# A two-layer graph network on one core: second buffers for the last node tiles, shorter lags of the node stage, and the second layer's first indices loaded ahead of the barrier

## The chip, the cores and the metric

The kernel runs on one core of a Trainium2 chip. The metric is the device time of one execution in microseconds; the profile's span is the part of it between the first and the last recorded instruction.

## The reference

Two layers over a graph of 12,500 nodes and 212,500 edges (each drawn edge in both directions, and one loop at each node), sorted by their `dst`. The first layer multiplies each node by one of eight matrices, by the type of the edge, and sums the messages at the edge's other end; the second passes node and edge attributes through a two-stage MLP with group norms, takes the mean at `dst` and passes it with the node through a second MLP. Both are added to their input and layer-normed:

```python
x_transformed = jnp.einsum('ni,rio->rno', x, weight)
out = jax.ops.segment_sum(x_transformed[edge_type, col], row, num_segments=N) + bias
x = _layernorm(x + out)
...
se = jnp.concatenate([x[row], edge_attr], axis=1)
h = relu(group_norm(se @ W1a + b1a, gn1a_w, gn1a_b))
h = relu(group_norm(h @ W1b + b1b, gn1b_w, gn1b_b))
agg = segment_sum(h, col) / maximum(cnt, 1.0)[:, None]
g = relu(group_norm(concatenate([x, agg], axis=1) @ W2a + b2a, gn2a_w, gn2a_b))
x = _layernorm(x + g @ W2b + b2b)
```

## The kernel before

The nodes stand in 98 tiles of 128, the edges in 1664 groups of 128; four groups are a **quad** (`QT = 4`), of which there are 416 (`Q`). The program has four phases with an all-engine barrier between them: `phase_tables` (the eight products of every node, and the index tables), `phase_edges0`, `phase_edges1` and `phase_nodes2` (the node part of the second layer). Each phase has one instruction stream for each engine, written out by hand, and the streams meet in semaphores only. Every edge phase has a branch for sorted keys that fit in windows (`windowed`, the one that runs here) and another for keys that do not.

`phase_edges0` is the first layer. It works through the quads in a software pipeline: `pipeline` gives each engine the steps 0, 1, 2, ..., and a stage with lag L works at step s on quad s - L. The steps between the ends are a hardware loop of four steps (`DEEP = 4`); those of the start and the end are written out. In a step GpSimd issues the quad's four gathers of products into `vals` (L742), by the indices `y_idx` that ScalarE has copied (L879). TensorE multiplies the edge attributes (L612) and then the gathered rows by one-hot matrices (L840). VectorE makes these one-hots (`picks`, L777) and those of the second layer (`hot`, L782, L786), and adds the sums into `acc` (L795), two quads behind. SyncE loads the attributes (L601) and stores their products (`edge_a`, L605) and the one-hots of two quads (L704).

Beside it runs the **node stage**: since the edges are sorted, tile i of `acc` is complete once a number of quads are summed, and every fourth step takes one tile on. A tile passes through `copy_node` (ScalarE, L624), `centre_node` (TensorE, L630), `square_node` (ScalarE, L636), `sum_squares` (VectorE, L642), `root` (ScalarE, L648), `scale_node` (VectorE, L652 and L657, writes `x1`), `save_x1` (SyncE, L661), `turn_node` (TensorE transpose, L667), `keep_turned` (ScalarE, L673, writes `xT`), `multiply_node` (TensorE, L680 for the bias and L681), `keep_node_products` (ScalarE, L687, writes `xa`) and `save_node_products` (SyncE, L691 and L692). The tables `xa` and `ux` that the last one writes are what the second layer reads. The lags that place these steps are in one line:

```python
NODE = DEEP * (COVER + 1)
SQUARE, VAR, SCALE, SAVE_X1, KEEP_T, KEEP_A, SAVE_A = NODE + 3, NODE + 4, NODE + 5, NODE + 8, NODE + 10, NODE + 15, NODE + 17
```

with `COVER = 10`. Tile i is copied and centred at step 44 + 4i, so tile 93 at step 416, the first one without a quad; tiles 93 to 97, and the later stages of some before them, are taken in written-out steps behind the loop, called the drain here. `x1`, `xT` and `xa` have one buffer each: the scaling waits for the transpose and the store of the tile before, the copy of `xT` for the multiply of the tile before, the copy of `xa` for both stores of the tile before. Behind the last step SyncE waits for all stores; then comes the barrier.

`phase_edges1` is the edge part of the second layer. SyncE loads the indices of quad q (`xa_idx`, L991) and, a step later, the edge products (L996); GpSimd waits for the indices and gathers four times 128 rows of `xa` (L1040); VectorE adds the two (L1193), and the MLP follows on all engines.

Of the kernel before, what the change touches and what calls it, by code (L numbers as in the profile page):

```python
# [35 lines left out]
P = 128  # L36
C = 128
R = 8
H = 256
# [7 lines left out]
QT = 4  # L47
QE = QT * P
T = 1664
Q = T // QT  # L50
# [22 lines left out]
DEEP = 4  # L73
# [27 lines left out]
def had(q, n):  # L101

    return q - n >= 0 if isinstance(q, int) else True
# [68 lines left out]
Y_TILES = N // P  # L172
# [365 lines left out]
def phase_edges0(nc, k):  # L538
# [4 lines left out]
    SQUARE, VAR, SCALE, SAVE_X1, KEEP_T, KEEP_A, SAVE_A = NODE + 3, NODE + 4, NODE + 5, NODE + 8, NODE + 10, NODE + 15, NODE + 17  # L543
    with ExitStack() as ctx:
# [16 lines left out]
        node, square, x1, xT = (sb(f"e0_{n}", [P, P], FP32) for n in ("node", "square", "x1", "xT"))  # L561
        xa = sb("e0_xa", [P, 2, H], FP32)
# [24 lines left out]
        x1_ready, turned, xT_ready, xa_ready, xa_kept, x1_out, xa_out = (  # L587
            sem(f"e0_{n}") for n in ("x1", "turned", "xT", "xa_ready", "xa_kept", "x1_out", "xa_out"))
# [61 lines left out]
        def scale_node(dve, i):  # L650
            dve.wait_ge(sd_ready, i + 1)
            nc.vector.reciprocal(rs[:], sd[:]).then_inc(reciprocal, 1)  # L652
            dve.wait_ge(reciprocal, i + 1)
            if had(i, 1):
                dve.wait_ge(turned, i)
                dve.wait_ge(x1_out, i * 16)
            nc.vector.tensor_scalar(x1[:], ps_s, rs[:, 0:1], None, ALU.mult).then_inc(x1_ready, 1)  # L657

        def save_x1(sp, i):
            sp.wait_ge(x1_ready, i + 1)  # L660
            sp.dma_start(k.x1[bass.ds(i * P, P), :], x1[:]).then_inc(x1_out, 16)  # L661

        def turn_node(pe, i):
            pe.wait_ge(x1_ready, i + 1)
            if had(i, 1):
                pe.wait_ge(xT_ready, i)
            nc.tensor.transpose(ps_t, x1[:], k.eye[:]).then_inc(turned, 1)  # L667

        def keep_turned(act, i):
            act.wait_ge(turned, i + 1)  # L670
            if had(i, 1):
                act.wait_ge(xa_ready, i)
            nc.scalar.copy(xT[:], ps_t).then_inc(xT_ready, 1)  # L673

        def multiply_node(pe, i):
            pe.wait_ge(xT_ready, i + 1)
            if had(i, 1):
                pe.wait_ge(xa_kept, i)
            both = ps_xa[:].rearrange("p l h -> p (l h)")
            nc.tensor.matmul(both, k.ones3[:], k.a_rows[:].rearrange("i l h -> i (l h)"), start=True, stop=False)  # L680
            nc.tensor.matmul(both, xT[:], k.wa_x[:].rearrange("p l h -> p (l h)"), start=False, stop=True).then_inc(xa_ready, 1)  # L681

        def keep_node_products(act, i):
            act.wait_ge(xa_ready, i + 1)
            if had(i, 1):
                act.wait_ge(xa_out, i * 32)
            nc.scalar.copy(xa[:], ps_xa[:]).then_inc(xa_kept, 1)  # L687

        def save_node_products(sp, i):
            sp.wait_ge(xa_kept, i + 1)  # L690
            sp.dma_start(k.xa[bass.ds(i * P, P), :], xa[:, 0, :]).then_inc(xa_out, 16)  # L691
            sp.dma_start(k.ux[bass.ds(i * P, P), :], xa[:, 1, :]).then_inc(xa_out, 16)  # L692

        def sync_steps(sp, windowed):
# [35 lines left out]
            sp.wait_ge(x1_out, 16 * Y_TILES)  # L730
            sp.wait_ge(xa_out, 32 * Y_TILES)
# [208 lines left out]
def phase_edges1(nc, k):  # L940
# [3 lines left out]
    with ExitStack() as ctx:  # L944
# [3 lines left out]
        xa_idx = sb("e1_xa_idx", [P, DEEP, QT], I32)  # L948
# [27 lines left out]
        idx_in = [sem(f"e1_idx_in{i}") for i in range(DEEP)]  # L976
# [468 lines left out]
def build(nc, k):  # L1445
# [8 lines left out]
    with ExitStack() as ctx:  # L1454
# [22 lines left out]
        k.issued = ctx.enter_context(nc.semaphore("issued"))  # L1477
        with ExitStack() as first_layer:
# [52 lines left out]
```

## Time and profile before

| | us |
|---|---|
| median of 3 runs | 4848.6 |
| lowest and highest of them | 4844.33, 4861.3 |
| the profiled execution, its own time | 4846.15 |
| its span | 4844.4 |
| busy: TensorE, VectorE, GpSimd, ScalarE | 4256.2, 3651.7, 3364.4, 2735.8 |

The profile is of one execution. In its rows a time is the start from the beginning of the span, then the duration, the engine (PE is TensorE, DVE is VectorE, ACT is ScalarE, POOL is GpSimd, SPq the DMA queue that SyncE feeds), the line, the operation, output and inputs, and in brackets the idle time of the engine just before it and what ended that. The end of a matmul is modelled. The first layer's loop lies between about 340 and 2433 us of the span, the second layer's edges between about 2477 and 4660.

### The profile page before, as it was taken

To read this page: it belongs to the slowest core of one execution; us is meant where nothing else is said; L and a number is where in the kernel's file an instruction comes from. 1 tells how busy PE (TensorE), PEld (TensorE's weight loads), DVE (VectorE), ACT (ScalarE), POOL (GpSimd) and SP (SyncE) were. 2 spreads that over 40 slices of the span, in tenths; PEclk is the share of its full clock that TensorE was granted. 3 is DMA by queue.
4 is the path that set the end of the run, shared out by engine and by line. 5 is a ranking of instruction groups with operands and counts; after the bars stand their busy time and mean duration, and the time that the engine had idled before them with its cause. 6 is when DMAs were issued, how large, how long until landed. Compare 5 with 4: busy or idle time off the path is not lost. (4 is left out here: it accounts for less than half of the span.)

```text
span 4844.4 us, 101283 instructions
## 1 busy us (share of the span) xinstructions
PE 4256.2 (88%) x26221; PEld 3484.1 (72%) x26221; DVE 3651.7 (75%) x5781; ACT 2735.8 (56%) x5198; POOL 3364.4 (69%) x3523
## 2 busy tenths in 40 slices
PE   6767788888888888888859999999999999999977
PEld 3336666666666666666648998999999999999966
DVE  8864455555555555555559999999999999999979
ACT  3332222222222222222248898889988899888955
POOL 3727777777777777777747777777777777777700
PEclk8879999999999999999979999999999999999999
DMA  5457777777777777777758888888888888788844
GB/s 209 171 208 256 242 259 261 261 261 262 264 256 262 265 261 263 262 261 262 259 190 243 245 244 242 246 245 246 243 244 245 244 246 244 242 247 244 245 155 150
DMA packets 524671, 1169.11 MB, mean 241 GB/s; under 512 B 152433, under 2 KB 208754, under 8 KB 523826
## 3 DMA queue, kind: packets, MB, share of 16 engines
q1 hardware_dynamic: 388898, 833.50, 50.9%
q0 software_dynamic: 134688, 328.18, 24.1%
q10 hardware_dynamic: 1008, 6.54, 0.3%
q8 instruction: 33, 0.54, 0.0%
q14 instruction: 44, 0.36, 0.0%
HBM read 767.99 MB, written 399.82 MB: 241 GB/s over the span
## 5 line engine op out<-in xcount | busy, mean ns | idle before, releaser
L1040 POOL DMA_INDIRECT e_xa<-xa_table,e_xa_idx x1664 | 1631.6, 981 | 550.1 <-issue 474.3
L742 POOL DMA_INDIRECT e_vals<-y_table,e_y_idx x1664 | 1582.7, 951 | 525.3 <-issue 461.7
L840 PE MATMUL e_ps_span<-e_picks,e_vals 128*128 128x256 f32 x3328 | 839.2, 396 | 361.4 <-DMA e_vals<-y_table,e_y_idx 329.6
L619 ACT COPY e_edge_a<-e_ps_a 128x1024 f32<-128x1024 f32 x416 | 420.9, 1012 | 1253.4 <-PE e_ps_a L612 1249.0
L840 PEld LDWEIGHTS e_ps_span<-e_picks,e_vals 128*128 128x128 f32 x3328 | 608.9, 192 | 583.2 <-issue 374.5
L612 PE MATMUL e_ps_a<-w1a_e,e_ea 128*128 128x256 f32 x3328 | 792.8, 381 | 15.5 <-DMA e_ea<-in_ea_T 15.5
L612 PEld LDWEIGHTS e_ps_a<-w1a_e,e_ea 128*128 128x128 f32 x3328 | 623.4, 192 | 140.2 <-issue 43.9
L795 DVE TENSOR_TENSOR acc<-e_ps_span,acc 128x256 f32 x832 | 353.6, 425 | 450.9 <-PE e_ps_span L840 203.6
L1080 PE MATMUL e_psB<-w1b_c,e_hT 128*128 128x128 f32 x3328 | 686.4, 288 | 0.0
L1081 PE MATMUL e_psB<-w1b_c,e_hT 128*128 128x128 f32 x3328 | 643.9, 275 | 0.0
L1130 ACT ACTIVATE e_hT<-e_psT,gn1a 128x512 f32<-128x512 f32 x832 | 635.5, 764 | 3.5 <-PE e_psT L1055 3.5
L782 DVE TENSOR_TENSOR e_hot<-e_ps_iota,rel 128x320 f32<-128x320 f32 x416 | 202.2, 486 | 545.6 <-DMA hot<-e_hot 545.6
L1080 PEld LDWEIGHTS e_psB<-w1b_c,e_hT 128*128 128x128 f32 x3328 | 503.3, 191 | 94.7 <-issue 94.7
L1193 DVE TENSOR_TENSOR e_a<-e_edge_a,e_xa 128x1024 f32<-128x1024 f32 x416 | 505.9, 1216 | 25.0 <-DMA e_xa<-xa_table,e_xa_idx 18.4
L777 DVE TENSOR_TENSOR e_picks<-e_ps_iota,src_rel 128x1024 f32<-128x1024 f32 x416 | 506.3, 1217 | 7.6
L1081 PEld LDWEIGHTS e_psB<-w1b_c,e_hT 128*128 128x128 f32 x3328 | 505.8, 192 | 0.0
L1186 DVE TENSOR_REDUCE e_ss_a<-e_sq_a 128x32 f32<-128x1024 f32 x416 | 503.0, 1209 | 0.0
L1214 DVE TENSOR_TENSOR e_norm_a<-e_a,e_rs_a 128x1024 f32<-128x1024 f32 x416 | 502.4, 1208 | 0.1
L1055 PE MATMUL e_psT<-eye,e_norm_a 128*128 128x128 f32 x3328 | 450.3, 278 | 40.3 <-DVE e_norm_a L1214 39.6
L1118 ACT ACTIVATE e_sq_a<-e_a 128x1024 f32<-128x1024 f32 x416 | 439.9, 1057 | 24.6 <-DVE e_a L1193 24.6
L1098 PE MATMUL e_psM<-e_h,e_hot 128*80 128x129 f32 x3328 | 436.4, 273 | 0.0
L1055 PEld LDWEIGHTS e_psT<-eye,e_norm_a 128*128 128x128 f32 x3328 | 360.0, 141 | 84.3 <-DVE e_norm_a L1214 42.7
(210 smaller groups left out, 5802.4 us busy)
## 6 DMA issues: line engine op xcount, KB each, us to landing
edge_a<-e_edge_a SPq DMA_DIRECT2D x416, 512.0 KB, 4.0
e_edge_a<-edge_a SPq DMA_DIRECT2D x416, 512.0 KB
e_ea<-in_ea_T SPq DMA_DIRECT2D x416, 256.0 KB, 3.2
hot<-e_hot SPq DMA_DIRECT2D x208, 360.0 KB
e_hot<-hot SPq DMA_DIRECT2D x208, 360.0 KB
y_table<-t_y SPq DMA_DIRECT2D x98, 512.0 KB, 2.8
e_vals<-y_table,e_y_idx POOLq DMA_INDIRECT x1664
e_xa<-xa_table,e_xa_idx POOLq DMA_INDIRECT x1664
```

The lines of the kernel that those rows point to most:

```text
L612: last = nc.tensor.matmul(ps_a[:, j * H:(j + 1) * H], ea[:, slot, j * P:(j + 1) * P], k.w1a_e[:], start=True, stop=True)
L742: nc.gpsimd.indirect_dma_start(vals[:, slot, j, :], None, k.y.rearrange("n (r c) -> (n r) c", r=R), bass.IndirectOffsetOnAxis(ap=y_idx[:, ...
L777: nc.vector.tensor_tensor(picks[:, slot], ps_iota[:, 0:SPAN].unsqueeze(1).broadcast_to((P, QT, SPAN)), spread(k.src_rel[:, bass.ds(q * QT, ...
L840: last = nc.tensor.matmul(ps_span[:, slot % RING, half * SPAN:(half + 1) * SPAN], vals[:, slot, j, :], picks[:, slot, j, :], start=j % PAI ...
L1040: nc.gpsimd.indirect_dma_start(xa[:, s, j, :], None, k.xa, bass.IndirectOffsetOnAxis(ap=xa_idx[:, s, j:j + 1], axis=0)).then_inc(gathered[ ...
L1055: last = nc.tensor.transpose(psT[:, half, j, :], norm_a[:, s, j * H + half * P:j * H + (half + 1) * P], k.eye[:])
L1080: nc.tensor.matmul(psB[:, s, j, :], hT[:, s, 0, j, :], k.w1b_c[:, 0, :], start=False, stop=False)
L1081: last = nc.tensor.matmul(psB[:, s, j, :], hT[:, s, 1, j, :], k.w1b_c[:, 1, :], start=False, stop=j == QT - 1)
L1130: nc.scalar.activation(flat(hT[:, s, half]), flat(psT[:, half]), ACT.Relu, bias=k.gn1a[:, 1, half:half + 1], scale=k.gn1a[:, 0, half:half ...
L1186: nc.vector.tensor_reduce(ss_a[:, s, :], groups(sq_a[:, s, :], QT * G), AX.X, ALU.add).then_inc(S["ss_a"], 1)
L1193: nc.vector.tensor_tensor(a[:, s, :], edge_a[:, s, :], xa[:, s].rearrange("p j h -> p (j h)"), ALU.add).then_inc(S["a"], 1)
L1214: nc.vector.tensor_tensor(groups(norm_a[:, s, :], QT * G), groups(a[:, at_slot(slot, GN_A, DEEP), :], QT * G), spread(rs_a[:, s, :], P, H ...
```

## The change

In the written-out steps behind the loop `x1`, `xT` and `xa` have two buffers that alternate from the first tile whose step lies there (`side_of`), with a semaphore for each side's stores; `earlier` gives how many tiles used the same side before. The waits in front of them are for the last user of the same side. The lags of `SAVE_X1`, `KEEP_T`, `KEEP_A` and `SAVE_A` become shorter by 2, 2, 3 and 4. The buffer of the second layer's indices and its semaphores are made in `build`, and SyncE issues the loads of its first four quads at the end of `phase_edges0`, ahead of its waits for the last stores.

```diff
-    SQUARE, VAR, SCALE, SAVE_X1, KEEP_T, KEEP_A, SAVE_A = NODE + 3, NODE + 4, NODE + 5, NODE + 8, NODE + 10, NODE + 15, NODE + 17
+    SQUARE, VAR, SCALE, SAVE_X1, KEEP_T, KEEP_A, SAVE_A = NODE + 3, NODE + 4, NODE + 5, NODE + 6, NODE + 8, NODE + 12, NODE + 13
+    last_tiles = lambda lag: -(-(Q - lag) // DEEP)
+    X1_LAST, XT_LAST, XA_LAST = last_tiles(SCALE), last_tiles(KEEP_T), last_tiles(KEEP_A)
+    side_of = lambda i, last: (i - last + 1) % 2 if isinstance(i, int) and i >= last else 0
+    earlier = lambda i, last: i if not (isinstance(i, int) and i >= last) else (i - last) // 2 + (last if side_of(i, last) == 0 else 0)
...
-        node, square, x1, xT = (sb(f"e0_{n}", [P, P], FP32) for n in ("node", "square", "x1", "xT"))
-        xa = sb("e0_xa", [P, 2, H], FP32)
+        node, square = (sb(f"e0_{n}", [P, P], FP32) for n in ("node", "square"))
+        x1, xT = (sb(f"e0_{n}", [P, 2, P], FP32) for n in ("x1", "xT"))
+        xa = sb("e0_xa", [P, 2, 2, H], FP32)
...
-            if had(i, 1):
+            side, n = side_of(i, X1_LAST), earlier(i, X1_LAST)
+            if isinstance(i, int) and i >= X1_LAST:
+                dve.wait_ge(turned, i - 1)
+            elif had(i, 1):
                 dve.wait_ge(turned, i)
-                dve.wait_ge(x1_out, i * 16)
-            nc.vector.tensor_scalar(x1[:], ps_s, rs[:, 0:1], None, ALU.mult).then_inc(x1_ready, 1)
+            if had(n, 1):
+                dve.wait_ge(x1_out[side], n * 16)
+            nc.vector.tensor_scalar(x1[:, side], ps_s, rs[:, 0:1], None, ALU.mult).then_inc(x1_ready, 1)
...
             act.wait_ge(turned, i + 1)
-            if had(i, 1):
+            if isinstance(i, int) and i >= XT_LAST:
+                act.wait_ge(xa_ready, i - 1)
+            elif had(i, 1):
                 act.wait_ge(xa_ready, i)
-            nc.scalar.copy(xT[:], ps_t).then_inc(xT_ready, 1)
+            nc.scalar.copy(xT[:, side_of(i, XT_LAST)], ps_t).then_inc(xT_ready, 1)
...
             act.wait_ge(xa_ready, i + 1)
-            if had(i, 1):
-                act.wait_ge(xa_out, i * 32)
-            nc.scalar.copy(xa[:], ps_xa[:]).then_inc(xa_kept, 1)
+            side, n = side_of(i, XA_LAST), earlier(i, XA_LAST)
+            if had(n, 1):
+                act.wait_ge(xa_out[side], n * 32)
+            nc.scalar.copy(xa[:, side], ps_xa[:]).then_inc(xa_kept, 1)
...
-            sp.wait_ge(x1_out, 16 * Y_TILES)
-            sp.wait_ge(xa_out, 32 * Y_TILES)
+            if windowed:
+                for q in range(DEEP):
+                    sp.dma_start(k.xa_idx[:, q, :], k.src_quads[q]).then_inc(k.idx_in[q], 16)
+            for side in range(2):
+                of_side = lambda last: len([i for i in range(Y_TILES) if side_of(i, last) == side]) if windowed else Y_TILES * (1 - side)
+                if of_side(X1_LAST):
+                    sp.wait_ge(x1_out[side], 16 * of_side(X1_LAST))
+                if of_side(XA_LAST):
+                    sp.wait_ge(xa_out[side], 32 * of_side(XA_LAST))
...
-                if (q := at(LOAD)) is not None:
+                if (q := at(LOAD)) is not None and not (windowed and isinstance(q, int) and q < DEEP):
```

The stores and the matmuls read the same side of the buffer (`side_of` again).

TensorE in the drain, before: two tiles' worth of instructions between its steps for the last quads and the end of the phase (L630 centres a tile, L667 transposes, L680 and L681 multiply).

```order
L630 MATMUL e_ps_node<-centre,e_node 128x128 [waits e0_x1,e0_node]
L667 MATMUL e_ps_node<-eye,e_x 128x128 [waits e0_xT,e0_x1]
L680 MATMUL e_ps_xa<-a_rows,ones 128x512 [waits e0_xa_kept,e0_xT]
L681 MATMUL e_ps_xa<-wa_x,e_xT 128x512
L630 MATMUL e_ps_node<-centre,e_node 128x128 [waits e0_x1,e0_node]
L667 MATMUL e_ps_node<-eye,e_x 128x128 [waits e0_xT,e0_x1]
L680 MATMUL e_ps_xa<-a_rows,ones 128x512 [waits e0_xa_kept,e0_xT]
L681 MATMUL e_ps_xa<-wa_x,e_xT 128x512
```

The same place in the changed kernel, where the four are L635, L676, L691 and L692:

```order
L635 MATMUL e_ps_node<-centre,e_node 128x128 [waits e0_x1,e0_node]
L691 MATMUL e_ps_xa<-a_rows,ones 128x512 [waits e0_xa_kept,e0_xT]
L692 MATMUL e_ps_xa<-wa_x,e_xT 128x512
L676 MATMUL e_ps_node<-eye,e_x 128x128 [waits e0_xT,e0_x1]
L635 MATMUL e_ps_node<-centre,e_node 128x128 [waits e0_x1,e0_node]
L691 MATMUL e_ps_xa<-a_rows,ones 128x512 [waits e0_xa_kept,e0_xT]
L692 MATMUL e_ps_xa<-wa_x,e_xT 128x512
L676 MATMUL e_ps_node<-eye,e_x 128x128 [waits e0_xT,e0_x1]
```

The multiply of a tile now stands ahead of the transpose of the next one.

ScalarE in the drain, before: the tiles' copy from `acc`, root, `xT`, square and product copy, one period.

```order
L624 COPY e_node<-acc 128x128 [waits e0_centred,e0_added_up]
L648 ACTIVATE e_sd<-e_ss,eps 128x1 [waits e0_reciprocal,e0_var]
L673 COPY e_xT<-e_ps_node 128x128 [waits e0_xa_ready,e0_turned]
L636 ACTIVATE e_square<-e_ps_node 128x128 [waits e0_var,e0_centred]
L687 COPY e_xa<-e_ps_xa 128x512 [waits e0_xa_out,e0_xa_ready]
```

And in the changed kernel (L629, L684, L699, L653, L641):

```order
L629 COPY e_node<-acc 128x128 [waits e0_centred,e0_added_up]
L684 COPY e_xT<-e_ps_node 128x128 [waits e0_xa_ready,e0_turned]
L699 COPY e_xa<-e_ps_xa 128x512 [waits e0_xa_out1,e0_xa_ready]
L653 ACTIVATE e_sd<-e_ss,eps 128x1 [waits e0_reciprocal,e0_var]
L641 ACTIVATE e_square<-e_ps_node 128x128 [waits e0_var,e0_centred]
```

`xT` and the product copy of earlier tiles now stand ahead of the root, and the product copy waits for one side's stores.

## Rows read from the trace of the kernel before

**Rows 1.** Instructions of L742 and L879: count, ns min/median/max, first and last start.

```profile
L742 POOL DMA_INDIRECT e_vals<-y_table,e_y_idx x1664: 947/952/1100, 340.3 to 2432.8; - x185
...
L879 ACT COPY e_y_idx<-y_rows x416: 176/197/220, 339.2 to 2424.1; 128x4 int32 x117, 128x4 int32<-128x4 int32 x22
```

**Rows 2.** Timeline of the boundary: start, duration, engine, line, [idle before <-releaser].

```profile
2469.29 0.59 ACT L687 COPY e_xa<-e_ps_xa 128x512 f32<-128x512 f32 x1 [3.65 <-DMA ux_table<-e_xa]
...
2470.27 1.21 SPq L692 DMA_DIRECT2D ux_table<-e_xa  x1
...
2474.37 0.83 SPq L991 DMA_DIRECT2D e_xa_idx<-in_src_quads  x2
2474.48 0.07 DVE L1172 MEMSET e_h<- 128x8 f32 x1 [15.53 <-PEq L544]
...
2476.92 0.95 POOL L1040 DMA_INDIRECT e_xa<-xa_table,e_xa_idx  x1 [43.17 <-DMA e_xa_idx<-in_src_quads]
```

**Rows 3.** Timeline of the drain's first turns, at the full clock.

```profile
2443.05 0.46 PE L630 MATMUL e_ps_node<-centre,e_node 128*128 128x128 f32 x2 [1.73 <-DVE e_x L657]
...
2443.72 0.58 ACT L687 COPY e_xa<-e_ps_xa 128x512 f32<-128x512 f32 x1
...
2444.75 1.12 PE L681 MATMUL e_ps_xa<-wa_x,e_xT 128*128 128x512 f32 x2
...
2446.83 0.59 ACT L687 COPY e_xa<-e_ps_xa 128x512 f32<-128x512 f32 x1 [0.42 <-DMA ux_table<-e_xa]
```

**Rows 4.** Timeline of a late turn of the drain, and the last multiply.

```profile
2453.10 0.27 ACT L673 COPY e_xT<-e_ps_node 128x128 f32<-128x128 f32 x1 [2.43 <-PE e_ps_xa L681]
...
2453.65 0.58 ACT L687 COPY e_xa<-e_ps_xa 128x512 f32<-128x512 f32 x1
...
2454.31 0.31 ACT L648 ACTIVATE e_sd<-e_ss,eps 128x1 f32<-128x1 f32 x1
...
2454.37 0.58 PE L680 MATMUL e_ps_xa<-a_rows,ones 3*128 3x512 bf16 x1 [0.41 <-ACT e_xa L687]
...
2454.85 0.35 DVE L657 TENSOR_SCALAR e_x<-e_ps_node,e_rs 128x128 f32<-128x128 f32 x1
...
2454.88 2.07 PE L681 MATMUL e_ps_xa<-wa_x,e_xT 128*128 128x512 f32 x2
...
2456.75 0.64 PE L630 MATMUL e_ps_node<-centre,e_node 128*128 128x128 f32 x2
...
2457.46 0.45 PE L667 MATMUL e_ps_node<-eye,e_x 128*128 128x128 f32 x1
...
2457.59 0.58 ACT L687 COPY e_xa<-e_ps_xa 128x512 f32<-128x512 f32 x1
...
2466.29 2.07 PE L681 MATMUL e_ps_xa<-wa_x,e_xT 128*128 128x512 f32 x2
```

**Rows 5.** Windows of 5 us: busy time by engine, granted clock, DMA share, GB/s.

```profile
2445.00:2450.00 5.00, 3.49 (x11) 1.50 (x10) 1.36 (x5) 2.18 (x8) 0.00 (x0) 0.94 0.39 131
2450.00:2455.00 5.00, 4.09 (x8) 1.68 (x8) 1.12 (x5) 2.08 (x8) 0.00 (x0) 0.50 0.19 66
```

The columns of these two are the window, its length, and the busy time of PE, PEld, DVE, ACT and POOL with their instructions.

**Rows 6.** Timeline of one period of the first layer's loop.

```profile
1516.36 0.18 ACT L879 COPY e_y_idx<-y_rows 128x4 int32 x1
...
1518.13 0.95 POOL L742 DMA_INDIRECT e_vals<-y_table,e_y_idx  x1 [0.31 <-issue]
...
1518.86 0.35 DVE L657 TENSOR_SCALAR e_x<-e_ps_node,e_rs 128x128 f32<-128x128 f32 x1
...
1521.66 0.35 SPq L601 DMA_DIRECT2D e_ea<-in_ea_T  x1
...
1522.42 1.99 PE L840 MATMUL e_ps_span<-e_picks,e_vals 128*128 128x256 f32 x8 [0.94 <-DMA e_vals<-y_table,e_y_idx]
```

**Rows 7.** Timeline of the loop, where a copy of indices is late.

```profile
610.83 0.18 ACT L879 COPY e_y_idx<-y_rows 128x4 int32<-128x4 int32 x1
...
614.85 0.95 POOL L742 DMA_INDIRECT e_vals<-y_table,e_y_idx  x1 [2.04 <-issue]
```

More of the change, by code:

```diff
@@ L586, in phase_edges0 @@
             sem(f"e0_{n}") for n in ("node", "centred", "squared", "var", "sd", "reciprocal"))
-        x1_ready, turned, xT_ready, xa_ready, xa_kept, x1_out, xa_out = (
-            sem(f"e0_{n}") for n in ("x1", "turned", "xT", "xa_ready", "xa_kept", "x1_out", "xa_out"))
+        x1_ready, turned, xT_ready, xa_ready, xa_kept = (sem(f"e0_{n}") for n in ("x1", "turned", "xT", "xa_ready", "xa_kept"))
+        x1_out, xa_out = [sem(f"e0_x1_out{i}") for i in range(2)], [sem(f"e0_xa_out{i}") for i in range(2)]
         block = ctx.enter_context(nc.Block())
@@ L666, in turn_node @@
                 pe.wait_ge(xT_ready, i)
-            nc.tensor.transpose(ps_t, x1[:], k.eye[:]).then_inc(turned, 1)
+            nc.tensor.transpose(ps_t, x1[:, side_of(i, X1_LAST)], k.eye[:]).then_inc(turned, 1)
         def keep_turned(act, i):
             act.wait_ge(turned, i + 1)
-            if had(i, 1):
+            if isinstance(i, int) and i >= XT_LAST:
+                act.wait_ge(xa_ready, i - 1)
+            elif had(i, 1):
                 act.wait_ge(xa_ready, i)
-            nc.scalar.copy(xT[:], ps_t).then_inc(xT_ready, 1)
+            nc.scalar.copy(xT[:, side_of(i, XT_LAST)], ps_t).then_inc(xT_ready, 1)
         def multiply_node(pe, i):
@@ L680, in multiply_node @@
             nc.tensor.matmul(both, k.ones3[:], k.a_rows[:].rearrange("i l h -> i (l h)"), start=True, stop=False)
-            nc.tensor.matmul(both, xT[:], k.wa_x[:].rearrange("p l h -> p (l h)"), start=False, stop=True).then_inc(xa_ready, 1)
+            nc.tensor.matmul(both, xT[:, side_of(i, XT_LAST)], k.wa_x[:].rearrange("p l h -> p (l h)"), start=False, stop=True).then_inc(xa_ready, 1)
         def keep_node_products(act, i):
             act.wait_ge(xa_ready, i + 1)
-            if had(i, 1):
-                act.wait_ge(xa_out, i * 32)
-            nc.scalar.copy(xa[:], ps_xa[:]).then_inc(xa_kept, 1)
+            side, n = side_of(i, XA_LAST), earlier(i, XA_LAST)
+            if had(n, 1):
+                act.wait_ge(xa_out[side], n * 32)
+            nc.scalar.copy(xa[:, side], ps_xa[:]).then_inc(xa_kept, 1)
         def save_node_products(sp, i):
+            side = side_of(i, XA_LAST)
             sp.wait_ge(xa_kept, i + 1)
-            sp.dma_start(k.xa[bass.ds(i * P, P), :], xa[:, 0, :]).then_inc(xa_out, 16)
-            sp.dma_start(k.ux[bass.ds(i * P, P), :], xa[:, 1, :]).then_inc(xa_out, 16)
+            sp.dma_start(k.xa[bass.ds(i * P, P), :], xa[:, side, 0, :]).then_inc(xa_out[side], 16)
+            sp.dma_start(k.ux[bass.ds(i * P, P), :], xa[:, side, 1, :]).then_inc(xa_out[side], 16)
         def sync_steps(sp, windowed):
@@ L947, in phase_edges1 @@
         pb = lambda n, s: ctx.enter_context(nc.psum_tensor(n, s, FP32))
-        xa_idx = sb("e1_xa_idx", [P, DEEP, QT], I32)
+        xa_idx = k.xa_idx
         edge_a = sb("e1_edge_a", [P, DEEP, QT * H], FP32)
@@ L975, in phase_edges1 @@
                   "n", "hbT", "turned_back", "h", "eq", "found", "counted", "sum", "out", "ones")}
-        idx_in = [sem(f"e1_idx_in{i}") for i in range(DEEP)]
+        idx_in = k.idx_in
         edge_a_in = [sem(f"e1_edge_a_in{i}") for i in range(DEEP)]
@@ L1477, in build @@
         k.issued = ctx.enter_context(nc.semaphore("issued"))
+        k.xa_idx = sb("xa_idx", [P, DEEP, QT], I32)
+        k.idx_in = [ctx.enter_context(nc.semaphore(f"idx_in{i}")) for i in range(DEEP)]
         with ExitStack() as first_layer:
```

2 lines of the change are left out of this document (1 added, 1 removed).

## The prediction, before the changed kernel was run

> **What bounds the kernel now.** I read the instructions of one line first. In the first layer's loop GpSimd starts 1664 gathers between 340.3 and 2432.8 us, one in 1.258 us, four to a quad, so 5.03 us a quad [rows 1]. Each is 0.95 us of work and 0.30 of issue with nothing between them: the loop is paced by GpSimd's issue of gathers, and what the other engines do in it is free so long as the indices of the next quad, which ScalarE copies (y_idx, L879), are there in time. The second layer's loop is not touched. Between the two lies the stretch that the change aims at: after the last gather of the first layer GpSimd stands idle for 43.17 us, to the first gather of the second at 2476.92 [rows 2]. All that follows starts from that gather, so a microsecond there is a microsecond of the kernel.
>
> What fills it: the last gather has to land, its sums are added, and centre(93) runs at 2443.05, freed by VectorE's scaling of tile 92 [rows 3]. Then tiles 93 to 97 go through the node stage with nothing beside them. Call a **turn** the stretch in which one tile is centred, the one before it scaled, and so on. There is one product copy (L687) to a turn: those at 2443.72 and 2446.83 are 3.11 us apart, those at 2453.65 and 2457.59 are 3.94 apart [rows 3, 4]. A late turn's rows read multiply(i-3), xT(i-2), product copy(i-3), multiply(i-2): the ring closes over one xT and one PSUM product, while root, scale and centre of later tiles lie beside the long multiply. The turns grow because the granted clock falls: 0.94 in 2445 to 2450, 0.50 (1.2 GHz) from there [rows 5]; the two passes of L681 go from 1.12 to 2.07 us [rows 3, 4].
>
> **The change part by part.** (a) **Second buffers.** They lift three waits: that of VectorE's x1 for turn(i-1) and its store, of ScalarE's xT for multiply(i-1), of ScalarE's product copy for the stores of the tile before. The PSUM tiles (ps_s, ps_t, ps_xa) stay single. Of the waits for a store, the last product copy shows the longest: multiply(97) ends at 2468.36, the copy starts at 2469.29, 0.9 us [rows 2, 4].
>
> (b) **Shorter lags.** They change the order in which each in-order engine takes its work, in the drain as in the loop. The drain's TensorE order was centre(i), turn(i-1), multiply(i-2); it becomes centre(i), multiply(i-2), turn(i-1). ScalarE's was copy(i), root(i-1), xT(i-2), square(i), product copy(i-3); it becomes copy(i), xT(i-2), product copy(i-3), root(i-1), square(i). So now turn(i-2) stands behind multiply(i-3) on TensorE; xT(i-2) waits for it on ScalarE; root(i-1) is queued behind xT(i-2) and the product copy; scale(i-1) on VectorE waits for root; and centre(i) waits for scale(i-1), with multiply(i-2) queued behind centre(i). Everything of a turn stands in one line, and the second buffers of xT and of the products release nothing, because what they release sits behind these queues. The turn at the low clock, from rows 4: centre 0.64, multiply 2.58 (L680's start to L681's end), turn 0.45, xT 0.27, product copy 0.58, root 0.31, from root's end to scale's end 0.58, handover to TensorE 0.14 (as from the product copy's end at 2454.23 to L680 at 2454.37): 5.55. ScalarE's rows overlap a little (a node copy fits between the product copy of 2453.65 and root of 2454.31 in 0.66 us), so I take 5.3, against 3.94 before. At the full clock centre takes 0.46, multiply 1.4 (1.12, and half of L680's 0.51) and turn about 0.3: 3.8 against 3.1.
>
> The sum: centre(93) stays at 2443.05, since it waits for scale(92) and this for VectorE's last sums. Two turns at 3.8 and two at 5.3 bring centre(97) to 2461.25. Behind it stand centre 0.64, three multiplies (95, 96, 97) at 2.58, and after the first and the second of them turn 0.45, xT 0.17 without the overlap, product copy 0.59 and handover 0.14: 0.64 + 7.74 + 2.70 + 0.1 = 11.2 us. The last product copy starts at 2472.4 instead of 2469.29 [rows 2]: **+3.2 us**.
>
> (c) **Indices ahead of the barrier.** At 2474.37 SyncE issues the first index load, VectorE's first instruction of the new stage is at 2474.48, and the gather, which waits for the indices, at 2476.92 [rows 2]. With the indices there, GpSimd can start when VectorE did: **-2.4 us**. The four loads cost SyncE four issues of 0.42 us, 1.7 us, behind the last store. That store's issue ends at 2471.48, and SyncE is past the barrier at 2474.37: 2.9 us, in which it waits for the store to land, cover the 1.7. If that cover were gone, the cost would be the 1.7; I take 0. The edge loads behind the barrier come 0.9 us sooner, by two index issues: nothing, as VectorE waits for the gather.
>
> (d) **The loop.** Here the lags act on some 90 tiles. The margin is ScalarE's copy of y_idx for quads with q mod 4 = 2, which stands behind root(i-1). At 1516.36 it is copied, and its first gather is at 1518.13: 1.6 us after its end [rows 6]. Where GpSimd truly waited for it, the copy of 610.83 ended 0.85 us before its first gather (at 611.86, which is 614.85 less 2.04 of idle time and 0.95 of work), and the next gather came after 2.04 us of idle time instead of 0.30: a stall of 1.7 us [rows 7]. Set beside each other, the 416 copies and the gathers [rows 1] give a lead of 3.5 us in the middle for these quads, 2.7 over the point of a stall, and three of them are at that point already. What moves: the multiply, 1.2 us with its bias pass (L681 alone 1.12 [rows 3]), goes from the third step of a period to the first. In the step behind that, TensorE had 0.94 us of waiting for the gather [rows 6], so 0.3 us of lateness is left for its matmuls, from which SyncE's store of the one-hots, VectorE's L782, its sum of squares and root follow. Leads shrink by 0.3 us of 2.7; one more quad, whose lead was 0.4 over the point, may stall: **+1.7 us**; bounds 0 and 5 (three more). SyncE now stores x1 before the next step's loads: x1 is written by 1519.21, the next load goes out at 1521.66 [rows 6], 2.4 us later, so this costs nothing while that holds.
>
> (e) The shifted buffers, the semaphores and the fewer unrolled steps of the start: nothing, no engine waits on them in a row.
>
> Together +3.2 - 2.4 + 1.7 = +2.5 us. The profiled execution took 4846.15 us (span 4844.4), which gives 4848.7; the median of the runs, 4848.6, lies 2.45 above it, which gives **4851**. No change is what I forecast: 0.3% of this kernel, 14.5 us, is about what a measurement can tell, and the three runs themselves lie 17 us apart.
>
> **The rivals.** *The buffers work as meant*: the ring of a turn is multiply, product copy, multiply, since xT is kept ahead: 2.58 + 0.59 + 0.25 = 3.4 us in place of 3.94 over five turns, -2.7, and the store's 0.9 goes: -3.6, with the indices -6.0, so 4842.6. For it: ScalarE's xT starts when L681 ends; against it, the order. The Trainium skill (Trainium Kernel Development and Optimization, Best Practices) asks for double buffers so that DMA overlaps compute, and would side with this rival; in the rows the last copy's wait for stores is 0.9 us. *The clock falls sooner*: with a longer turn TensorE is busy for less of it; if 0.50 is granted from the first turn on, two turns cost 5.3 instead of 3.8: +3.0, so 4854. Rows 5 show the fall at a busy time of 3.49 us in 5, which leaves open when it comes now. The Trainium skill (TensorE: Matmul & The Clock Gate, Why this matters for your kernels) says that idle gaps between bursts of matmuls bring the low clock back; the trace agrees in kind. *The indices bring nothing*: the four issues hold SyncE at the barrier, or GpSimd is late for another reason: the 2.4 are not won and up to 1.7 lost, 4853.5 to 4855. *Slower, at one place*: SyncE's store of x1 ahead of the next step's loads. If VectorE scales later than the 2.4 us of slack allow, SyncE's loads and one-hot stores go late, VectorE waits for those in L782 and scales later still, and the y_idx behind root is late for GpSimd. It decides once the leads have lost 2.7 us in the middle; half a microsecond beyond it in each of some 97 periods is 48 us, 4899. For it: VectorE waits for those stores in L782 already; against: both slacks are near half a quad.
>
> **How the numbers follow.** The forecast 0.57, buffers as meant 0.12, clock sooner 0.10, no gain from the indices 0.13, slower in the loop 0.05, and 0.03 for a gain I have no row for. The first four all lie within 0.3%: 0.92 same, 0.05 slower, 0.03 faster. A gain of 14.5 us would need a third of the 43.17 us. The range reaches from 4842.6, less 1.6 for the spread of runs, 4841, to the forecast with five microseconds in the loop and no gain from the indices, 4856.7, plus 5.3 for that spread (the highest run lies 12.7 over the median), 4862.
>
> **What would show it.** Right: late turns of 5.3 us between product copies, with root behind the product copy; the last copy near 2472.4 plus what the loop added; the first gather within 0.3 us of VectorE's memset; gathers in the loop still 1.258 us apart. Wrong: turns of 3.4; a gather 2 us behind the memset; gaps in the gathers at every fourth quad.

## The result and the profile after

The changed kernel takes 4982.86 us (median of 4 runs, 4967.87 to 4987.59), beside 4852.55 us for the kernel before on the same chip (4 runs, 4844.33 to 4861.3): a ratio of 1.0259, interval [1.0236, 1.0281]. It is slower by 2.6%, where no change was forecast. The profiled execution took 4967.87 us with a span of 4966.1, which is 121.7 us over the span before.

The page comes first: the granted clock and GpSimd's busy share over the span in 40 slices, and the row of the first layer's gathers (busy, mean ns of one, idle before).

```profile
POOL 4727777777777677677747777777777777777710
...
PEclk8889999999999999899978999999999999999999
...
L762 POOL DMA_INDIRECT e_vals<-y_table,e_y_idx x1664 | 1582.2, 951 | 641.3 <-issue 482.3
```

These are the gathers of [rows 1]: as many, each as long, and they now run from 339.6 to 2547.8 us. That is one in 1.328 us in place of 1.258, 115 us more for the loop. So the time was lost in the loop, on nothing that the second buffers touch. The gaps stand in the waits of the stretch 600 to 2500 us (who waits, for what: us, times, longest):

```profile
DVE acc L815 <- issue: 293.0, 236, 2.7
PEld e_ps_span L860 <- DVE acc L815: 249.7, 83, 4.4
PE e_ps_span L860 <- DVE acc L815: 161.6, 60, 3.2
POOL e_vals L762 <- ACT e_y_idx L899: 120.0, 111, 3.1
PE e_ps_node L635 <- DVE e_x L666: 84.7, 83, 2.6
```

GpSimd waits for ScalarE's indices 111 times and up to 3.1 us. In the kernel before, over 600 to 2400 us, that row read 31.7 us, 104 times, 0.3 us at most, and the third row 13.8 us, 12 times. Gaps of more than 0.4 us, where 0.30 is usual, stood in front of 3 gathers in the loop before, and stand in front of 112 now.

One period of the loop after the change, in order of time (start, duration, engine, line, idle before and releaser):

```profile
1600.65 0.33 SPq L717 DMA_DIRECT2D hot<-e_hot  x1
...
1604.87 0.49 DVE L802 TENSOR_TENSOR e_hot<-e_ps_iota,rel 128x320 f32<-128x320 f32 x1 [5.04 <-DMA hot<-e_hot]
...
1607.57 0.99 DVE L815 TENSOR_TENSOR acc<-e_ps_span,acc 128x256 f32 x2 [2.21 <-issue]
1608.47 0.27 DVE L647 TENSOR_REDUCE e_ss<-e_square 128x1 f32<-128x128 f32 x1
1608.61 3.42 PE L860 MATMUL e_ps_span<-e_picks,e_vals 128*128 128x256 f32 x8 [2.47 <-DVE acc L815]
1608.78 0.29 ACT L653 ACTIVATE e_sd<-e_ss,eps 128x1 f32<-128x1 f32 x1 [5.05 <-DVE e_ss L647]
1608.98 0.18 ACT L899 COPY e_y_idx<-y_rows 128x4 int32 x1
1610.02 0.95 POOL L762 DMA_INDIRECT e_vals<-y_table,e_y_idx  x1 [0.86 <-ACT e_y_idx L899]
...
1611.47 0.99 DVE L815 TENSOR_TENSOR acc<-e_ps_span,acc 128x256 f32 x2 [1.05 <-issue]
1612.66 0.35 DVE L666 TENSOR_SCALAR e_x<-e_ps_node,e_rs 128x128 f32<-128x128 f32 x1
1613.07 0.49 PE L635 MATMUL e_ps_node<-centre,e_node 128*128 128x128 f32 x2 [1.04 <-DVE e_x L666]
1613.80 1.13 PE L692 MATMUL e_ps_xa<-wa_x,e_xT 128*128 128x512 f32 x2
1614.76 1.89 PE L617 MATMUL e_ps_a<-w1a_e,e_ea 128*128 128x256 f32 x8
1616.49 1.89 PE L860 MATMUL e_ps_span<-e_picks,e_vals 128*128 128x256 f32 x8
1618.33 1.89 PE L617 MATMUL e_ps_a<-w1a_e,e_ea 128*128 128x256 f32 x8
...
1620.40 0.35 SPq L606 DMA_DIRECT2D e_ea<-in_ea_T  x1
...
1621.64 0.33 SPq L717 DMA_DIRECT2D hot<-e_hot  x1
```

Read downwards: SyncE stores the one-hots; 4.2 us later VectorE may overwrite them (L802). 2.2 us of "issue" stand between that and the next sum (L815). Behind this sum, in VectorE's order, stands the sum of squares, then ScalarE's root, and only behind root the indices that GpSimd is waiting for (1608.98, gather 1610.02). That is a branch, and it ends at GpSimd. The other branch goes on in VectorE's own order: the one-hots and the sum of its next step (to 1612.46), then the scaling, 4.1 us after the end of the sum before. Root had ended at 1609.07 and is not what holds it. Behind the scaling stand TensorE's centring and, since the change, the multiply; behind that the attribute matmuls of two quads. SyncE's next load of attributes waits until the second of these has ended (1620.22, load at 1620.40), and the next one-hot store (1621.64) stands behind this load in SyncE's order. The last row is the first again, one tile later. I call this the **ring**. Once round it takes 20.99 us here: 4.2 for the store, 8.2 on VectorE, 7.2 on TensorE, 1.4 on SyncE. The gathers want a tile in 16 x 1.258 = 20.13 us. From the bias pass of the multiply (1613.48) to the next matmuls (1614.76) it is 1.28 us; by my estimate the ring without it would take 19.7 us, under the pace. Over the whole loop a period measures 16 x 1.328 = 21.25 us. Before the change the multiply stood in the third step of the period, behind the matmuls that release the load, and so outside the ring.

The clock moves too. Windows of that stretch (us; busy and count of PE, PEld, DVE, ACT, POOL; granted clock, DMA share, GB/s), and of the loop's middle:

```profile
1601.00:1606.00 5.00, 5.00 (x24) 4.18 (x22) 0.49 (x1) 1.33 (x3) 3.78 (x5) 1.00 0.94 305
1606.00:1611.00 5.00, 2.53 (x8) 1.92 (x8) 2.71 (x6) 1.38 (x4) 3.49 (x4) 0.80 0.98 345
1611.00:1616.00 5.00, 3.96 (x14) 2.29 (x13) 3.22 (x7) 0.00 (x0) 3.81 (x4) 0.86 0.54 178
...
1000.00:2000.00 1000.00, 822.93 (x3255) 643.54 (x3254) 491.64 (x973) 262.92 (x607) 707.03 (x744) 0.92 0.74 245
```

Behind TensorE's wait for L815 (2.47 us in the timeline above) the granted clock falls from the higher of its two levels, 2.4 GHz, to the lower, 1.2 GHz; the window has 0.80 in the mean. The quad's matmuls L860 behind the wait take 3.4 us (1608.61 to 1612.03) where 1.9 to 2.0 is usual. In this period that costs nothing: TensorE waits 1.04 us more for the scaling afterwards, and centring and multiply run at the full clock. In the next period they do not:

```profile
1634.38 0.79 PE L635 MATMUL e_ps_node<-centre,e_node 128*128 128x128 f32 x2 [0.47 <-DVE e_x L666]
1635.64 2.08 PE L692 MATMUL e_ps_xa<-wa_x,e_xT 128*128 128x512 f32 x2
```

Of the timeline's 84 periods between 600 and 2400 us, 56 take 8.0 to 8.6 us from the centring to the next one-hot store, as the one shown above; 28 take 9.0 to 11.3, nearly all with rows at the low clock as here. In the mean over all 84 that is 0.6 us a period. The mean from 1000 to 2000 us was 1.00 before and is 0.92. The Trainium skill (TensorE: Matmul & The Clock Gate, Why this matters for your kernels) warns of idle gaps between bursts of matmuls, as they bring the low clock back. The trace agrees in kind, in the loop as well as in the drain.

The drain and the boundary:

```profile
2570.47 2.08 PE L692 MATMUL e_ps_xa<-wa_x,e_xT 128*128 128x512 f32 x2
2572.34 0.42 PE L676 MATMUL e_ps_node<-eye,e_x 128*128 128x128 f32 x1
2572.80 0.27 ACT L684 COPY e_xT<-e_ps_node 128x128 f32<-128x128 f32 x1 [2.29 <-PE e_ps_node L676]
2572.96 0.59 ACT L699 COPY e_xa<-e_ps_xa 128x512 f32<-128x512 f32 x1
2573.43 0.31 ACT L653 ACTIVATE e_sd<-e_ss,eps 128x1 f32<-128x1 f32 x1
2573.97 0.35 DVE L666 TENSOR_SCALAR e_x<-e_ps_node,e_rs 128x128 f32<-128x128 f32 x1
2574.47 0.77 PE L635 MATMUL e_ps_node<-centre,e_node 128*128 128x128 f32 x2 [1.71 <-DVE e_x L666]
...
2578.19 0.59 ACT L699 COPY e_xa<-e_ps_xa 128x512 f32<-128x512 f32 x1
```

```profile
2590.51 0.59 ACT L699 COPY e_xa<-e_ps_xa 128x512 f32<-128x512 f32 x1 [2.77 <-PE e_ps_xa L692]
2591.50 0.70 SPq L705 DMA_DIRECT2D ux_table<-e_xa  x1
2592.45 2.28 SPq L745 DMA_DIRECT2D xa_idx<-in_src_quads  x4
2596.37 1.29 SPq L1016 DMA_DIRECT2D e_edge_a<-edge_a  x3
2596.47 0.07 DVE L1192 MEMSET e_h<- 128x8 f32 x1 [11.68 <-PEq L548]
2597.17 0.95 POOL L1060 DMA_INDIRECT e_xa<-xa_table,xa_idx  x1 [48.46 <-issue]
```

In the drain all of a turn stands in one line, multiply, turn, xT, product copy, root, scale, centre, as the forecast had it: product copies at 2572.96 and 2578.19, 5.23 us apart, where the turn before was 3.94 [rows 4]. From the last gather of the first layer to the first of the second it is 49.42 us, and was 44.12 by the same count [rows 1, 2]: +5.3. With the loop's 115 that is 120.3 of the span's 121.7.

### The profile page after: what moved, and what is told of

It is laid out like the page before. It is cut to its first block and busy times, and to the rows that moved or that the text cites. A ratio compares the mean times of both kernels' runs of the same rounds, so it can differ in the third digit from the quotient of the medians.

```text
span 4966.1 us, 101516 instructions
## 1 busy us (share of the span) xinstructions
PE 4353.6 (88%) x26221; PEld 3604.8 (73%) x26221; DVE 3652.3 (74%) x5781; ACT 2731.1 (55%) x5198; POOL 3369.5 (68%) x3523
## 5 line engine op out<-in xcount | busy, mean ns | idle before, releaser
L762 POOL DMA_INDIRECT e_vals<-y_table,e_y_idx x1664 | 1582.2, 951 | 641.3 <-issue 482.3
L1060 POOL DMA_INDIRECT e_xa<-xa_table,xa_idx x1664 | 1635.1, 983 | 555.3 <-issue 514.4
L860 PE MATMUL e_ps_span<-e_picks,e_vals 128*128 128x256 f32 x3328 | 909.2, 422 | 315.9 <-DVE acc L815 163.7
L860 PEld LDWEIGHTS e_ps_span<-e_picks,e_vals 128*128 128x128 f32 x3328 | 690.5, 211 | 477.8 <-DVE acc L815 256.0
L617 PE MATMUL e_ps_a<-w1a_e,e_ea 128*128 128x256 f32 x3328 | 828.0, 394 | 15.5 <-DMA e_ea<-in_ea_T 15.5
L617 PEld LDWEIGHTS e_ps_a<-w1a_e,e_ea 128*128 128x128 f32 x3328 | 654.9, 199 | 160.7 <-issue 50.3
L815 DVE TENSOR_TENSOR acc<-e_ps_span,acc 128x256 f32 x832 | 353.6, 425 | 567.9 <-issue 330.3
L802 DVE TENSOR_TENSOR e_hot<-e_ps_iota,rel 128x320 f32<-128x320 f32 x416 | 201.4, 484 | 545.8 <-DMA hot<-e_hot 545.8
```

The lines of the kernel that those rows point to most:

```text
L617: last = nc.tensor.matmul(ps_a[:, j * H:(j + 1) * H], ea[:, slot, j * P:(j + 1) * P], k.w1a_e[:], start=True, stop=True)
L762: nc.gpsimd.indirect_dma_start(vals[:, slot, j, :], None, k.y.rearrange("n (r c) -> (n r) c", r=R), bass.IndirectOffsetOnAxis(ap=y_idx[:, ...
L860: last = nc.tensor.matmul(ps_span[:, slot % RING, half * SPAN:(half + 1) * SPAN], vals[:, slot, j, :], picks[:, slot, j, :], start=j % PAI ...
L1060: nc.gpsimd.indirect_dma_start(xa[:, s, j, :], None, k.xa, bass.IndirectOffsetOnAxis(ap=xa_idx[:, s, j:j + 1], axis=0)).then_inc(gathered[ ...
```

## The experiments

The expectations on record state their own theories. The main ones are the ring with the multiply in it (theory R); SyncE's store of x1 ahead of the loads (S, the slower rival of the prediction); and, later, ScalarE's root ahead of the index copy as a cause by itself (Y). "Pace" below is microseconds per gather of the first layer, 1.258 before and 1.328 after. Ratios are to the kernel before, on the same chip.

**e1: the change with x1's store early and every other lag as before** (second buffers and early indices stay).

```diff
-    ... NODE + 6, NODE + 8, NODE + 12, NODE + 13
+    ... NODE + 6, NODE + 10, NODE + 15, NODE + 17
```

> The changed kernel with only the store of x1 early: SAVE_X1 stays at NODE + 6, the multiply, the product copy and its stores go back to NODE + 10, + 15 and + 17. Theory R (a ring through TensorE: centre, multiply, the next two steps' attribute matmuls, SyncE's one-hot store, its landing, VectorE's sums and root, scaling, the next centre; the multiply's 1.2 us per period now lies in it): the multiply is out of the ring, so the first layer's gathers are again 1.258 us apart, the last one starts near 2433 us, and the ratio to the kernel before is 1.000 within 0.002. Theory S (SyncE waits for x1 ahead of the next step's loads and stores): nothing is undone, the last gather stays near 2548 us, ratio 1.023 to 1.028.

Measured: 4854.33 us, 0.9983 [0.9967, 0.9999], pace 1.263. With the store of x1 early nothing is lost, so it does not cost what the slower rival said. The loss hangs on the lags of the multiply and of what follows it.

**e2: the kernel before, with multiply and product copy early.**

```diff
-    ... NODE + 8, NODE + 10, NODE + 15, NODE + 17
+    ... NODE + 8, NODE + 8, NODE + 12, NODE + 17
```

> The kernel before with the multiply at NODE + 8 in place of NODE + 10 (and, because TensorE's multiply waits for it, the product copy at NODE + 12 in place of + 15); single buffers, store of x1 at + 8, stores of the products at + 17, index loads behind the barrier. Theory R: nearly all of the loss is here, last gather of the first layer near 2548 us (2530 to 2555), ratio 1.021 to 1.027. Theory S: last gather near 2433 us, ratio 1.000 within 0.003.

Measured: 5286.77 us, 1.0869 [1.0839, 1.09], pace 1.518, far more than expected, and by another wait. One of ScalarE's rows of the product copy:

```profile
1600.80 0.59 ACT L687 COPY e_xa<-e_ps_xa 128x512 f32<-128x512 f32 x1 [9.20 <-DMA ux_table<-e_xa]
```

With one buffer and a copy at step NODE + 12, the store of tile i-1, at step NODE + 17 of its own tile, is NODE + 13 by the count of tile i. The copy waits for a store that is issued a step later: 637.2 us in all over 600 to 2400 us. So this run says nothing of the ring; it shows what a lag shortened without the one that depends on it can do.

**e6: the kernel before, with multiply, product copy and its stores at the change's steps.**

```diff
-    ... NODE + 8, NODE + 10, NODE + 15, NODE + 17
+    ... NODE + 8, NODE + 8, NODE + 12, NODE + 13
```

> The kernel before with multiply, product copy and their stores at NODE + 8, + 12 and + 13, so that the product copy no longer waits for stores that stand in SyncE's next step (as it did with the stores at + 17); x1's store stays at + 8, single buffers, no early index loads. Theory R: this is the whole loss of the change: last gather of the first layer at 2540 to 2555 us, ratio 1.022 to 1.028. If it stays near 1.087, the loss of the earlier run was not the stores' place.

Measured: 5011.63 us, 1.0287 [1.0238, 1.0336], pace 1.352. The whole loss is there, without second buffers, early indices or an early store of x1. It lies a little above the changed kernel and above what was expected. The intervals overlap, and where the excess comes from stays open.

**e3: the change with all lags of before** (second buffers and early indices alone), **and e5: the same with the multiply one step later** (NODE + 11, still outside the ring).

> The changed kernel with all the lags of before: second buffers in the drain and the index loads ahead of the barrier alone. Both theories: the loop as before, last gather near 2433 us. In the drain the order is that of before, with xT and the product copy free of their single buffers: late turns of 3.4 to 3.95 us instead of 5.2; the index loads save up to 2.4 us less some 0.8 us at the barrier. First gather of the second layer 44.1 us behind the last of the first before; here 38 to 42. Ratio 0.9985 to 1.000.

> The changed kernel with the lags of before, but the multiply one step later, at NODE + 11 (the fourth step of a period). Theory R: TensorE's work is the same as in the slow kernel, only outside the ring, so the loop keeps 1.258 us a gather and the last gather is near 2433 us; ratio 0.998 to 1.002. If it is slow too (over 1.005), it is not the ring but any step that holds a multiply beside a full one.

Measured: e3 4855.98 us, 0.9975 [0.9962, 0.9989], pace 1.267; e5 4860.43 us, 0.9994 [0.9979, 1.001], pace 1.266. Neither loses against the kernel before on the same chip. Their last gathers, at 2446.7 and 2446.4 us, are 14 us later than the 2433 expected; but the kernel before took 4869.16 us there (median), and the profile with 2433 is of an execution of 4846.15, so paces are not to be compared this finely between chips. The buffers did less in the drain than e3 expected: its late turns are 3.95 us, as before, and from the last gather to the first of the second layer it is 46.4 us. One piece at the end is shorter, 10.89 us from centre(97) to the last product copy instead of 12.54, but the stretch as a whole is not. So e3's one profiled execution does not show where the 0.25% comes from; that stays open.

**e4: the change with the multiply at the second step of a period.**

```diff
-    ... NODE + 6, NODE + 8, NODE + 12, NODE + 13
+    ... NODE + 6, NODE + 9, NODE + 12, NODE + 13
```

> The changed kernel with the multiply at NODE + 9, in the second step of a period, behind the transpose and ahead of the third step's attribute matmuls. Theory R: still inside the ring (centre, two steps' matmuls, one-hot store), so the loss stays: last gather 2530 to 2560 us, ratio 1.018 to 1.030. If only the first step is too full, it goes: ratio under 1.008.

Measured: 4979.05 us, 1.0271 [1.0246, 1.0296], pace 1.331. The second step still stands ahead of the matmuls that release the one-hot store, so the multiply is in the ring and the loss is whole. With e5 this places the border between the second step and the fourth: it matters which step the multiply stands in, and not that it moved. e4 and e5 differ in the later lags too, and no run moves the product copy alone; but in the changed kernel ScalarE has no idle time in front of any of its 83 product copies between 600 and 2400 us.

**e7: the change with a shorter ring.** VectorE's sum of squares and scaling go to the head of their steps. The sum of squares comes ahead of that step's one-hots and their wait for the store; the scaling, one step later, comes ahead of its own step's one-hots and sum.

```diff
                 for slot, at in spans(dve, SCALE):
+                    if (i := tile_at(slot, at, VAR)) is not None:
+                        sum_squares(dve, i)
+                    if (i := tile_at(slot, at, SCALE)) is not None:
+                        scale_node(dve, i)
...
-                    if (i := tile_at(slot, at, VAR)) is not None:
-                        sum_squares(dve, i)
-                    if (i := tile_at(slot, at, SCALE)) is not None:
-                        scale_node(dve, i)
```

> The changed kernel with all its lags, and VectorE's sum of squares and its scaling taken first in their steps, ahead of picks, hot and the sums. Theory R (ring through the one-hots' landing, VectorE's sums, scaling, centre, multiply, attribute matmuls): the landing and both sums leave the ring, so the gathers go back to 1.258 to 1.27 us apart, last gather 2433 to 2450 us, ratio 0.995 to 1.003. A theory by which TensorE's first step is simply too full with the multiply in it (5.7 us of matmuls in 5.03) keeps the loss: last gather near 2548.

Measured: 4844.71 us, 0.9958 [0.994, 0.9977], pace 1.256. All of the change's lags are kept and the loss is gone. The page's row of the gathers, their waits for indices over 600 to 2400 us, two of VectorE's rows, and the window 1000 to 2000 us:

```profile
L762 POOL DMA_INDIRECT e_vals<-y_table,e_y_idx x1664 | 1582.5, 951 | 521.4 <-issue 483.2
...
POOL e_vals L762 <- ACT e_y_idx L899: 11.6, 38, 0.3
...
1608.04 0.49 DVE L806 TENSOR_TENSOR e_hot<-e_ps_iota,rel 128x320 f32<-128x320 f32 x1 [3.32 <-DMA hot<-e_hot]
...
1611.69 0.35 DVE L666 TENSOR_SCALAR e_x<-e_ps_node,e_rs 128x128 f32<-128x128 f32 x1
...
1000.00:2000.00 1000.00, 825.63 (x3483) 632.79 (x3483) 533.75 (x1045) 280.23 (x648) 757.28 (x797) 1.00 0.80 262
```

GpSimd's idle time falls from 641.3 to 521.4 us, no gather between 600 and 2400 us waits longer than 0.3, and the clock is back at 1.00. The expectation was wrong in one thing: the store's landing and one sum stay in the ring, since the scaling at 1611.69 still follows the wait of 1608.04. What left it is a whole step of VectorE's work. The scaling starts 1.2 us after the start of the sum ahead of it (1610.51), and in the changed kernel 5.1 us after it (1607.57 to 1612.66). That is 3.9 us off a ring that was about 1 us too long.

**e8 and e9: the multiply done twice**, in the changed kernel (in the ring) and in the one before (outside it). Each tile's bias pass and multiply are issued again, with the same result.

```diff
+            nc.tensor.matmul(both, xT[:, side_of(i, XT_LAST)], k.wa_x[:].rearrange("p l h -> p (l h)"), start=False, stop=True)
+            nc.tensor.matmul(both, k.ones3[:], k.a_rows[:].rearrange("i l h -> i (l h)"), start=True, stop=False)
```

> The changed kernel with the multiply of each tile done twice in its place (bias pass and product, 1.3 to 1.4 us more of TensorE for each tile, same result). Theory R: the ring grows by as much, 97 times: the last gather comes 120 to 145 us later than in the changed kernel, 2668 to 2693 us, ratio 1.047 to 1.058. If other slack takes it up, under 60 us more.

> The kernel before with the multiply of each tile done twice in its place, NODE + 10 (same result): the work on TensorE that slowed the changed kernel by a further 200 us, here in the third step of a period. Theory R: behind centre's ring, it meets the waits for gathers: last gather of the first layer at 2433 to 2460 us, ratio 1.000 to 1.010. If TensorE's load as such counts, the loss is of the size of that 200 us, ratio 1.03 or more.

Measured: e8 5188.42 us, 1.0674 [1.063, 1.0718], pace 1.453, its last gather 208.6 us later than in the changed kernel; e9 4882.08 us, 1.0071 [1.005, 1.0093], pace 1.276, its last gather 27 us later than before. The same added work costs nearly eight times as much in the ring. For e8 120 to 145 us were expected; the 2.1 us a period are more than the 1.3 of the added pair. Its own TensorE rows show why:

```profile
1606.95 1.15 PE L692 MATMUL e_ps_xa<-wa_x,e_xT 128*128 128x512 f32 x2
1608.03 0.60 PE L693 MATMUL e_ps_xa<-a_rows,ones 3*128 3x512 bf16 x1
1608.57 2.08 PE L694 MATMUL e_ps_xa<-wa_x,e_xT 128*128 128x512 f32 x2
```

The second pair runs at the low clock, behind a wait of 2.00 us for the scaling at 1606.21: 2.08 us for what took 1.15.

**e11: the change with root one step later on ScalarE**, so that the index copy no longer stands behind it.

```diff
+    ROOT = SCALE + 1
...
-                    if (i := tile_at(slot, at, SCALE)) is not None:
+                    if (i := tile_at(slot, at, ROOT)) is not None:
                         root(act, i)
```

> The changed kernel with ScalarE's root one step later (NODE + 6), so that the y_idx of the third quad of a period no longer stands behind it. Theory Y (the loss is the late y_idx, behind root behind VectorE): the copies of y_idx are in time and the loop goes back to 1.258 us a gather, ratio near 1.000. Theory R: the ring through TensorE is as long as before and GpSimd waits for something else; last gather 2520 to 2560 us, ratio 1.018 to 1.028.

Measured: 4984.46 us, 1.0237 [1.0202, 1.0273], pace 1.338. Its gathers' waits over 600 to 2500 us:

```profile
POOL e_vals L763 <- PE e_ps_span L861: 150.9, 94, 4.4
POOL e_vals L763 <- ACT e_y_idx L900: 48.1, 158, 0.3
```

The long waits for the indices are gone, and as much time is now waited for TensorE to free the gathered rows. VectorE's scaling hardly waits for the later root (0.6 us in all), so the later root brought no wait of its own. The index copy was the place where the lateness showed, not its cause.

**e10: the lags of before, with second buffers, early indices and e7's order on VectorE. e12: the kernel of e7 again**, on the chip of e10.

> Second buffers and early index loads, the lags of before, and VectorE's sum of squares and scaling first in their steps. Theory R: ring and y_idx both have slack, all gathers 1.258 us apart; the drain keeps the order of before with turns of at most 3.95 us. Ratio 0.993 to 0.997, not slower than the kernel with the change's lags and the same order on VectorE.

> The changed kernel with VectorE's sum of squares and scaling first, once more beside the one with the lags of before: its drain has turns of 5.2 us at the low clock, so its boundary is 3 to 6 us longer, and the ratio 0.994 to 0.998.

Measured: e10 4838.65 us, 0.9979 [0.9969, 0.9988], e12 4842.52 us, 0.9984 [0.9971, 0.9998], both with a little less gain than expected. Both have the pace 1.256, which is GpSimd's issue alone. From the last gather to the first of the second layer it is 41.39 us in e10 and 43.36 in e12, where the shorter lags give late turns of 5.2 us: 2.0 longer, where 3 to 6 were expected. So e10 is the fastest kernel on that chip, 0.2% under the kernel before and, by the two ratios (0.9979 / 1.0259), 2.7% under the changed one. e7's ratio of 0.9958 on another chip, for the same kernel as e12, shows how far such small gains can be trusted. The change's lags are worth nothing even where they do no harm. The rows of e10's boundary:

```profile
2465.21 0.58 ACT L699 COPY e_xa<-e_ps_xa 128x512 f32<-128x512 f32 x1 [2.77 <-PE e_ps_xa L692]
...
2471.99 0.95 POOL L1060 DMA_INDIRECT e_xa<-xa_table,xa_idx  x1 [40.44 <-issue]
```

## Why the prediction was wrong

**The failed step is (d), the loop**: +1.7 us with bounds of 0 and 5 was predicted, and +115 measured. Its reading of what moves was right, the multiply from the third step of a period to the first, and so was its list of who comes late: TensorE's matmuls, the one-hot store, L802, the sum of squares and root. It stopped one link short. From VectorE's sums the lateness goes on, in VectorE's order, to the scaling, and through the centring to the next multiply, and the list is a ring. What joins the matmuls to the store, which it left open, is SyncE's load of attributes: it waits for them, and the store stands behind it. Two errors followed.

- *A stock set against a rate.* The step took 0.3 us of lateness off a lead of 2.7 us, once. Round a ring, what is over the pace is added in every period: 21.25 - 20.13 = 1.1 us in 104 periods. A lead of 2.7 us is used up after three. The slower rival of the prediction did multiply by the 97 periods, but in the wrong place: it blamed SyncE's x1 store. e1 has that store early and loses nothing, and e6 has it at its old step and loses all.
- *A wait counted as slack.* TensorE's 0.94 us of waiting for the gather [rows 6] was to swallow most of the 1.2 us. That the gather ended that wait says that TensorE was early at this place in that period. It says nothing of the path from the matmuls over the one-hot store back to TensorE, which has no gather in it.

Shown: the lags of the multiply and of what follows it are the cause (e1 and e3 without them lose nothing, e6 with them alone loses all); work in the ring costs each period, and outside it little (e8 against e9); a shorter ring on VectorE ends the loss with every lag kept (e7, and e12 again); the index copy behind root is no cause (e11). That of these lags it is the multiply's that counts rests on e4 and e5, on e8, and on the product copy that never waits. How the ring's growth divides can be read from the trace, though no run separates it: of the 1.3 us that a period is over the pace between 600 and 2400 us (21.46 in the mean of 84), some 0.6 is the low clock between centring and store, and the rest is there without it.

**(a), the second buffers: nothing in the turns, as argued, and something at the end.** With the change's lags the turn closes over queues, and e3 shows that with the old lags late turns are not shortened either (3.95 beside 3.94). The rival in which the buffers work as meant (turns of 3.4 us) is out in both. The Trainium skill (Trainium Kernel Development and Optimization, Best Practices) asks for double buffers to overlap transfers with compute. The late turns show nothing of it. The end of the drain does. e6 has the change's lags and single buffers: its centres take 19.82 us from 93 to 97 where the changed kernel's take 19.76, but from centre(97) to the last product copy it is 12.59 us and not 10.81, and that copy waits for a store:

```profile
2628.60 0.59 ACT L687 COPY e_xa<-e_ps_xa 128x512 f32<-128x512 f32 x1 [4.49 <-DMA ux_table<-e_xa]
```

That is 1.8 us, and 1.7 with the old lags (e3). The prediction has it, without naming it, in the 11.2 us of (b), a sum with no wait for a store in it. That the single PSUM product tile and the in-order engines close the turn is argued from the rows and was not tested.

**(b), the drain: right in kind and nearly in size.** Late turns 5.24, 5.23 and 5.23 us for a forecast of 5.3; centre(97) to the last product copy 10.81 for 11.2. Only one turn ran at the high clock (4.06 us) and not two, so that centre(93) to centre(97) takes 19.76 us and not 18.2, and the term is +4.3 in place of +3.2. That is the rival in which the clock falls sooner, at half of its price. Beside it centre(93) comes 12.19 us behind the last gather, not 10.25: the last quad's matmuls wait 2.32 us for their gathers and then take 3.62 us, at the low clock, where they took 1.99 before. That is +1.9 that no step had.

**(c), the indices: mis-sized.** -2.4 us predicted, -1.0 measured (from the last product copy to the first gather 6.66 us, before 7.63). The gather does come right behind VectorE's memset, 0.70 us instead of 2.44, but the memset itself is 0.8 us later: the four loads hold SyncE for 2.28 us, and it seems that the wait for the last store does not cover all of them. Over the profiled executions, the stretch is 7.3 to 7.6 us in the four without early indices and 6.2 to 7.7 in the ten with them, so what they give is between nothing and about 1 us.

**(e)**: no row speaks against its zero.

## What to carry to other kernels

In a software pipeline over several in-order engines, follow the work that you move until it comes back to itself: a lead hides a lateness that happens once, but on a ring that closes in each period only the ring's length against the pace counts. A wait that ends with the pacing engine is slack only for the paths that go through that wait. When a ring is too long, reorder one engine so that the urgent step (here the scaling) does not stand behind a whole step of its other work (one-hots and a sum). Here that gave back the loop's 115 us with every lag kept.

## What the runs showed of the hardware

- TensorE's clock can fall in the middle of a busy loop: behind 2.47 us of idle time in a period of 21 it went from 2.4 to 1.2 GHz and back; the mean is 0.80 in that window and 0.92 over 1000 us, with TensorE busy for 82% of it. Not each such wait does it: the kernel before waits for gathers up to 2.2 us and 266.6 us in all over 600 to 2400 us, and keeps 1.00 at 83%, as e7 does.
- The slower clock feeds back, where it lasts into the ring. Behind such a wait the same eight matmuls took 3.4 us in place of 1.9 to 2.0. In the period shown a later wait hid that; in 28 of 84 periods the stretch from the centring to the store grew from 8.6 us, up to 11.3.
- Between a wait of VectorE for a DMA and its next sum stood up to 2.7 us of "issue", 2.2 in the median (2.21 at 1607.57), in the changed kernel's loop.
